# A vision block on eight cores: FFN bias preset by VectorE, output bias and norms on GpSimd, five taps on TensorE

### What does this kernel compute?

```python
# per image: x [64, 64, 64 channels] -> h [4096 tokens, 256]
y = depthwise_conv3x3(x, conv_w) + conv_b
y = y @ proj_w.T + proj_b
y = gelu(y)
h = y * rsqrt(mean(y*y) + 1e-4) * norm_w              # "z" is y * norm_w in the kernel

xn = layernorm(h)                                     # no gain
q, k, v = xn @ Wq + bq, xn @ Wk + bk, xn @ Wv + bv    # 16 heads of 16
q, k = softmax(q, over the 16), softmax(k, over the 16)
ctx = k.T @ v                                         # per head, over all 4096 tokens
h = h + ((q @ ctx) / (q . sum(k)) + q) @ Wo + bo

xn = layernorm(h)
f = gelu((layernorm(xn) * g1 + b_ln1) @ ternary(w1).T + b1)       # 256 -> 1024
h = h + (layernorm(f) * g2 + b_ln2) @ ternary(w2).T + b2          # 1024 -> 256
```

### What does the change do?

1. **FFN bias.** `up` loses its fifth product. Before each `up`, VectorE copies the bias row (broadcast over all partitions, `b1_bc`) into the PSUM bank (`preset`, 32 times, 128 x 512 fp32) and the four products accumulate onto it. `high_b1`, `low_b1` and the bias rows go; `add_b1` becomes one full-height instruction a half instead of two single rows. `fold_b1` is done earlier, among the keys.
2. **Output product.** The bias product (L429, 16 of them) goes, and VectorE's `split_out_bias`. GpSimd adds bo to z_own (`add_bo`, 8 times, 128 x 512), and `add_h` waits for that.
3. **Norm of z.** Tiles 2 and 3 of each block go from ScalarE to GpSimd (`NORM_Z = "AAPP"`, 16 of 32), and with them `epsilons`, the negation of the mean and `split_vectors` go from VectorE to GpSimd.
4. **Loads.** x's first rows are SyncE's first issue. Columns and the projection's bias are issued from ScalarE. bo and b1 come broadcast to all partitions.
5. **Taps.** `PE_TAPS = (0, 9, 5, 5, 5)`: two taps more for each of blocks 2, 3 and 4.
6. **Start.** 20 fp16 products of zeros (256 columns) open TensorE's list (`warm_up`). The identity is built first; mask, ones and sel come in a later group of constants. A Gelu of one column comes ahead of the first `gelu_g`.
7. All four lists are in a new order; the last of each is kept but for a few places.

```diff
-PE_TAPS = (0, 9, 3, 3, 3)
+PE_TAPS = (0, 9, 5, 5, 5)
+WARM = 20
+NORM_Z = "AAPP"
...
-                load(cols[:], cols_in, "cols_in")
                 load_x(0)
                 load(proj[:], proj_in, "proj_in")
-                load(brow[0:1, :], rows_in_, "rows_in")
                 load_x(1)
...
+                def warm_up():
+                    pe.wait_ge(S["zeros_done"], 1)
+                    for _ in range(WARM):
+                        mm(psX[1][:, 0:D], zeros[:, 0:P], zeros[:], start=True, stop=True)
...
-                        ins = mm(psK[j][:, u * D:(u + 1) * D], unit_rows[:], out_bias[:], start=False, stop=True, skip_group_check=True)
...
-                    need(pe, S[free], count)
-                    ps = psP[s % 2]
+                    pe.wait_ge(S["preset_done"], 2 * T * m + s + 1)
-                    mm(ps[:], unit_rows[:], b1_rows[:, n], start=False, stop=True).then_inc(S["f1_done"], 1)
...
+                def load_columns():
+                    act.dma_start(cols[:], cols_in).then_inc(S["cols_in"], 16)
+                    act.dma_start(brow[0:1, :], rows_in_).then_inc(S["rows_in"], 16)
...
+                def epsilons(a):
+                    pool.wait_ge(S["ssq_done"], 2 * a + 2)
+                    ts(smA[:, a, 0, :], ssq[:, a % 2, :], 1.0 / D, TOK_EPS, ALU.mult, ALU.add)
+                    ts(smA[:, a, 1, :], ssq[:, a % 2, :], LN_EPS / (D * XS * XS), ...)
...
+                def add_bo(a):
+                    pool.wait_ge(S["hw_done"], a + 1)
+                    tt(part, part, bo_bc.unsqueeze(1).to_broadcast([P, 2, D]), ALU.add).then_inc(S["hb_done"], 1)
+                def norm_z(a, t):
+                    pool.wait_ge(S["shiftA_done"], a + 1)
+                    need(pool, S["m_done"], 2 * (a - XR + 1))
+                    ts(xs[:, a % XR, t, 0:D - 1], src, smA[:, a, 3, t:t + 1], smA[:, a, 5, t:t + 1], ALU.mult, ALU.add)
...
+                def preset(m, s, free, count):
+                    if m == 0:
+                        dve.wait_ge(S["b1_added"], 2)
+                    need(dve, S[free], count)
+                    half = s // T
+                    copy(psP[s % 2][:], b1_bc[:, half * HALF:(half + 1) * HALF]).then_inc(S["preset_done"], 1)
```

More of the change, by code:

```diff
@@ L999, in _ @@
                 high_x2(2, 1)
+                gelu_g(1, 7)
                 square_g(1, 7)
+                high_g(1, 2)
+                high_g(1, 3)
+                gelu_g(2, 0)
                 high_g(1, 4)
-                gelu_g(2, 0)
+                gelu_g(2, 1)
                 square_g(2, 0)
-                gelu_g(2, 1)
                 square_g(2, 1)
@@ L1230, in _ @@
                 normalise(0, 0)
+                norm_z(4, 2)
+                norm_z(4, 3)
                 normalise(0, 1)
+                normalise(1, 0)
+                epsilons(5)
                 weigh(6, 0)
+                normalise(1, 1)
                 power_z(5)
+                mean_z(5)
+                norm_z(5, 2)
+                norm_z(5, 3)
+                normalise(2, 0)
+                epsilons(6)
+                normalise(2, 1)
                 weigh(6, 1)
-                mean_z(5)
@@ L1236, in _ @@
-                normalise(1, 0)
-                normalise(1, 1)
+                epsilons(7)
                 weigh(7, 0)
@@ L1281, in _ @@
                 norm_h2(0, 3)
+                weigh_h(6)
+                residual(0)
                 add_q(2, 0)
-                residual(0)
                 add_q(2, 1)
+                add_bo(6)
                 residual(1)
+                normalise(11, 0)
                 power_h2(1)
@@ L1662, in _ @@
+                shift(2, 0)
+                head_sums(1)
                 stats_z(5, 0)
-                invert_sums(0)
-                compare()
+                shift(2, 1)
+                low_xT(3, 0)
+                low_xT(3, 1)
+                invert_sums(1)
                 stats_z(5, 1)
-                epsilons(5)
+                under(0)
                 gather_z(5)
-                low_xT(3, 0)
-                top(2, 1)
+                top(3, 0)
+                low_xT(4, 0)
                 variance_z(5)
-                low_xT(3, 1)
@@ new lines, in _ @@
+                invert_den(2, 1)
+                invert_den(2, 2)
+                divide(2, 1)
+                divide(2, 2)
+                low_x2(0, 0)
+                invert_den(2, 3)
+                low_x2(0, 1)
+                divide(2, 3)
+                head_sums(11)
+                add_h(1, 0)
+                preset(0, 2, "g_done", 1)
+                stats_h2(1, 0)
+                preset(0, 3, "g_done", 2)
+                add_h(1, 1)
+                stats_h2(1, 1)
+                preset(0, 4, "g_done", 3)
@@ L1800, in _ @@
+                gather_h2(1)
+                invert_sums(11)
+                preset(0, 5, "g_done", 4)
                 variance_h2(1)
+                preset(0, 6, "g_done", 5)
+                low_g(0, 0)
+                low_g(0, 1)
+                low_g(0, 2)
                 add_h(2, 0)
+                preset(0, 7, "g_done", 6)
+                stats_h2(2, 0)
+                preset(1, 0, "g_done", 7)
+                add_h(2, 1)
+                low_g(0, 3)
+                stats_h2(2, 1)
@@ L1880, in _ @@
                 low_g(3, 6)
+                low_g(3, 7)
                 scale_out(2, 3)
[L1882 removed]
                 center_out(3, 0)
```

931 lines of the change are left out of this document (459 added, 472 removed).

### What did one profiled run look like?

One profiled execution on the slowest core, in us unless ns is written; L12 is line 12 of the kernel. 1 busy time (PEld: TensorE's weight loads), 2 busy tenths in 40 slices (PEclk: granted clock), 3 DMA queues, 4 the chain that ended last, 5 costly groups with the idle time before them and its releaser, 6 DMA issues. The chain is left out here.

```text
span 250.6 us, 4229 instructions; the slowest of 8 cores (248.0 to 250.6 us)
## 1 busy us (share of the span) xinstructions
PE 220.9 (88%) x1434; PEld 165.7 (66%) x1434; DVE 184.6 (74%) x405; ACT 153.2 (61%) x350; POOL 126.3 (50%) x160
## 2 busy tenths in 40 slices
PE   0798388586989999999989989999999999999990
PEld 0653246355867887887778866679677767768780
DVE  0718999979999999998989987274447733744485
ACT  2446389959989561200433156697589497887850
POOL 6029385625686596946651889704620570034040
PEclk9999889779999999999999999999999999999998
DMA  5990000000000000000000000000002000101013
GB/s 105 322 374 14 0 5 0 1 0 0 3 0 4 1 0 3 0 0 0 3 0 3 1 0 0 3 0 0 3 1 84 3 0 0 46 0 46 1 67 101
DMA packets 4255, 7.47 MB, mean 30 GB/s; under 512 B 517, under 2 KB 2952, under 8 KB 3978
## 3 DMA queue, kind: packets, MB, share of 16 engines
q1 hardware_dynamic: 4234, 7.21, 8.8%
HBM read 5.11 MB, written 2.10 MB: 29 GB/s over the span
## 5 line engine op out<-in xcount | busy, mean ns | idle before, releaser
L1544 DVE SCALAR_TENSOR_TENSOR e_keys<-psX,g2c,xs 128x512 f16<-128x512 f32 x32 | 23.8, 748 | 23.9 <-ACT xs L821 23.7
L450 PE MATMUL psP<-w1T,xs 128*128 128x512 f16 x128 | 32.9, 379 | 0.0
L337 PE MATMUL psM<-xs,e_keys 128*128 128x256 f32 x128 | 30.4, 384 | 1.7 <-POOL e_keys L1098 1.7
L467 PE MATMUL psM<-w2T,xs 128*128 128x256 f16 x128 | 29.5, 273 | 0.0
L328 PE MATMUL psK<-wqk_hi,xT_hi 128*128 128x256 f16 x96 | 26.7, 278 | 3.2 <-DVE xT_lo L1397 2.9
L467 PE MATMUL psM<-w2T,e_keys 128*128 128x256 f16 x128 | 29.5, 272 | 0.0
L337 PEld LDWEIGHTS psM<-xs,e_keys 128*128 128x128 f32 x128 | 23.3, 190 | 6.4 <-POOL e_keys L1098 3.7
L328 PE MATMUL psK<-wqk_hi,xT_lo 128*128 128x256 f16 x96 | 26.8, 279 | 0.0
L328 PE MATMUL psK<-wqk_lo,xT_hi 128*128 128x256 f16 x96 | 26.7, 279 | 0.0
L821 ACT ACTIVATE xs<-psX,g2c 128x512 f16<-128x512 f32 x32 | 21.7, 683 | 7.0 <-PE psX L457 7.0
L808 ACT ACTIVATE late<-psP,gelu_scale 128x512 f32<-128x512 f32 x32 | 21.8, 683 | 6.4 <-PE psP L451 6.2
(11 more groups left out here) (166 smaller groups left out, 539.2 us busy)
## 6 DMA issues: line engine op xcount, KB each, us to landing
late<-in_w SPq DMA_DIRECT2D x2, 1024.0 KB, 9.4
out<-y SPq DMA_DIRECT2D x6, 256.0 KB, 2.1
xpad<-in_x SPq DMA_DIRECT2D x3, 264.0 KB, 6.5
late<-in_wqk SPq DMA_DIRECT2D x1, 512.0 KB, 6.9
out<-y SPq DMA_DIRECT2D x4, 128.0 KB, 1.8
late<-in_last SPq DMA_DIRECT2D x1, 384.0 KB, 7.9
xpad<-in_x SPq DMA_DIRECT2D x1, 330.0 KB, 6.3
bc<-in_bc SPq DMA_DIRECT2D x2, 128.0 KB, 6.4
```

The costliest lines, as they stand in the source:

```text
L337: ins = mm(psM[0][:, h * D:(h + 1) * D], e_keys[:, a % ER, t, h * P:(h + 1) * P], xs[:, a % XR, t, :], start=(a == 0 and t == 0 and h == 0 ...
L450: mm(ps[:], xa[:, h, t * P:(t + 1) * P], w1T[:, h, n], start=(k == 0 and xa is x2T_hi[m % 2]), stop=False)
L467: ins = mm(psM[t // 2][:, (t % 2) * D:(t % 2 + 1) * D], ga[:, c % HB, t * P:(t + 1) * P], w2T[:, c, :], start=(c == 0 and t % 2 == 0 and g ...
L1544: stt(g_lo[:, c % HB, :], psX[c % 2][:], g2c[:, c:c + 1], g_hi[:, c % HB, :], ALU.mult, ALU.subtract).then_inc(S["glo_done"], 1)
```

### What were the times without the change?

| | us |
|---|---|
| median of 3 runs (251.85 to 252.75) | 252.45 |
| the profiled execution | 252.29 |
| its span on the slowest core, core 4 (others 248.0 to 249.9) | 250.6 |
| TensorE (PE) busy | 220.9 (88%) |
| VectorE (DVE) busy | 184.6 (74%) |
| ScalarE (ACT) busy | 153.2 (61%) |
| GpSimd (POOL) busy | 126.3 (50%) |

### What was expected?

VectorE was taken to bound 20 to 61.3 us, both VectorE and TensorE near full to 152.8, TensorE alone to 244.9. Terms -7.3 - 1.5 - 5.4 = -14.2 from 252.29 gave 238.1, said as 238.0; range 230 to 246.

### Faster or slower?

Faster: a run takes 5.1% less time than it did.

The changed kernel takes **239.83 us** (median of 4 runs, 238.09 to 240.02) against 252.3 for the kernel before, run beside it; the ratio is 0.9491, 95% interval 0.9443 to 0.9538. Forecast were 238.0 and 230 to 246. The profiled execution took 239.87 us, with a span of 238.1 on core 1, the slowest. Some executions of any version fall into a slower state of the chip; all medians, ranges and ratios here leave those out.

What follows compares the result with a forecast made beforehand.

Steps and rivals of the forecast that it cites:

- Beginning: Before 20 us: x lands 0.4 us earlier, warm-up gives faster first taps, projection and first GELU come some 2.5 us earlier.
- Front: Stage from 20 us to block 2's last logits at 61.3: ends near 54, minus 7.3 us, bounds minus 11 and minus 2.
- 36.6 us from 15.5: not before 52 ... I take 54: GpSimd's work up to block 2's logits, started at 15.5 us, ends no earlier than 52; with waits, 54 was taken.
- The floor: Earliest end of GpSimd's work up to block 2's logits: 36.6 us of work from 15.5, so not before 52.
- GpSimd takes over the front: Rival, chance 0.17: eight norms on GpSimd each hold a VectorE instruction 0.62 us, middle gives nothing; total 245 us.
- the 5.1 us counted as taken off VectorE: Between 20 and 61.3 us: six taps at 0.85 us each leave VectorE, 5.1 us less work.
- Clock: Between 20 and 61.3 us: TensorE saves some 3.5 us if its clock stays at the upper level.
- Middle: Stage from 61.3 us to the first up at 152.8: minus 1.5 us, bounds plus 2 and minus 4.
- FFN: First up to last down: 7.9 us of bias products removed, 2.5 of waits added; minus 5.4, bounds 0 and 8.
- the count of late pairs: Between first up and last down: all 16 pairs of ups wait 0.15 us each for presets, 2.5 us in sum.
- a bank's turn: One PSUM bank's cycle of up, GELU, its sum, preset and three hand-offs between first up and last down: 2.6 us.
- The slow rival (257): Rival, chance 0.05: presets waiting in VectorE's in-order queue bound the stage from first up to last down; total 257 us.

Runs made afterwards that it cites:

- the fastest: The changed kernel with GpSimd's weigh(0, .) back ahead of centre_weights and all of z's norm back on ScalarE: 234.25 us, ratio 0.9277.

### Why was the prediction nearly right, step by step?

**Beginning: right, and too cautious.** The first GELU was forecast near 15 us and stood at 13.1. Taps at the upper level were forecast at 0.21 us a piece and took 0.24. What was missed is the transfer: x was given 0.4 us for its earlier issue and gained more in flight, 2.2 us between the slowest cores of the two profiles (6.3 and 4.1). Either edit, taken back alone, costs about 2 us. The Trainium skill, TensorE: Matmul & The Clock Gate (Part 1), has the throttled state as the default and activity as what releases it; the run without the warm-up (0.48 us a piece at first, on one core 0.40 still in the next twelve) agrees.

**Front: the term that was mis-sized.** Forecast -7.3, measured -3.9 on the slowest core. The term is "36.6 us from 15.5: not before 52 ... I take 54". Its size in work was fair: on cores 0 and 2 the logits end at 52.8 and 52.4. Two things that it left out are what the other cores show.

First, the start. The floor began at 15.5 us, the first `weigh` as soon as its GELU allows; in the new list both halves of `centre_weights` stand ahead of it, where one did before, and their load is there only between 11.4 and 16.9 us depending on the core. The prediction costed the instructions that were added to GpSimd, not what stands ahead of them. Before, on core 4, the wait for this load ended long before the GELU at 17.43. Cores 3 and 6 have the late load and the upper clock level throughout the front; they end at 54.6 and 54.4, some 2 us later.

Second, the clock, below: 2.9 us on core 1.

Moving half of the norm cost 3.0 us against leaving it on ScalarE, so this part of the change is a loss; together with the queue 5.6. The rival "GpSimd takes over the front", given 0.17, is right that this work on GpSimd is paid for; its price per norm is not what the taps show: it has each of eight norms hold a VectorE instruction for its 0.62 us, 5 us together, and without the norms the nine taps on core 4 are shorter by 0.8 in all. Its 245 assumed that 5.3 us of the front and the middle's 1.5 would go; 3.4 of the front went, on core 1, and the clock had a part in them.

The price of meeting GpSimd is seen in single rows: a tap that started 0.02 us after a `weigh` of 1.27 us took 1.79 us, and the statistics of VectorE, which read one tensor, took 0.75 for two beside another `weigh` (18.59), less than twice their mean of 0.41. The Trainium skill, GPSIMD Engine Reference (Key points), names as contending the VectorE instructions with two SBUF inputs; the rows agree. The count of taps fell from 15 to 9, but their mean rose from 0.85 to 1.12 us: of the 5.1 us counted as taken off VectorE 12.7 - 10.1 = 2.6 came.

**Clock.** The forecast assumed that TensorE would keep its upper level in the front and so save 3.5 us. On core 1 it did not:

```profile
43.40:53.60 10.20, 8.93 (x41) 6.81 (x42) 8.11 (x20) 5.74 (x17) 6.75 (x18) 0.50 0.01 2
84.30:87.70 3.40, 3.40 (x15) 3.12 (x14) 3.28 (x11) 1.82 (x3) 2.55 (x4) 0.50 0.00 0
```

These are two stretches at 1.2 GHz on that core in the changed kernel. Core 3 has the upper level throughout its front:

```profile
20.00:57.40 37.40, 29.46 (x188) 19.72 (x189) 34.66 (x83) 27.57 (x73) 34.57 (x58) 1.00 0.11 46
```

Its load landed 0.7 us later than core 1's (15.55 and 14.84), and yet its logits end 2.9 us earlier and its first `up` comes 2.9 us earlier. So the 10.2 us at the lower level cost core 1 at least 2.9 us, most of the 3.5 that the forecast counted on. What made the clock fall is open: TensorE waited as much on core 3 just before, 1.8 us busy of the 5 from 40 to 45 against 1.7 on core 1. The ranking of the versions goes with the clock too: means of 0.955 to 0.968 with three taps (243.3 us), 0.992 to 0.998 in the fastest (234.25 us). Which is cause and which effect in that ranking, the runs do not separate: gaps of TensorE come with the lower level, and the lower level makes the next gap.

**Middle.** Forecast -1.5, measured -2.6 by the boundaries and -0.4 like for like. Why the gain is small stays open. GpSimd's eight norms in this stage are not the reason: with all of them back on ScalarE the middle takes 88.3 us on every core, against 87.6 to 88.8 here. The cores at 88.8 are 1, 3, 6 and 7, where the clock falls for a stretch near 84 us; the others lie near 87.6.

**FFN: right size by the boundaries, too pessimistic in its parts.** Forecast -5.4 as -7.9 of products plus 2.5 of hand-off waits; measured -6.0, or -8.2 on the same work. By the window the products gave all that was counted and the waits did not come (TensorE idle 0.04 us, where about 3 was forecast). The preset was put at 0.66 us and took 0.69, so the step that failed is the count of late pairs. The 2.2 us of other work at one tight place of the list were taken for every pair. On average two ups come every 86.1 / 16 = 5.4 us, and a bank's turn needs 2.6. In the order of time:

```profile
175.33 0.69 DVE L1518 COPY psP<-b_bc 128x512 f32<-128x512 f32 x1 [0.30 <-ACT late L819]
...
176.69 0.69 ACT L819 ACTIVATE late<-psP,gelu_scale 128x512 f32<-128x512 f32 x1
...
176.93 1.03 PE L454 MATMUL psP<-w1T,xs 128*128 128x512 f16 x4
...
177.50 0.69 DVE L1518 COPY psP<-b_bc 128x512 f32<-128x512 f32 x1
...
179.10 1.03 PE L454 MATMUL psP<-w1T,xs 128*128 128x512 f16 x4
```

The presets end at 176.02 and 178.19, each 0.9 us ahead of its `up`. The slow rival (257) did not come. With each preset doubled the FFN grew by 10.6 us where VectorE's work alone asks for 1.3, so the rival's mechanism, the hand-off, is real and only one more copy per `up` away.

**Sum.** The front fell short by 3.4, the middle beat its term by 1.1 and the FFN by 0.6: 238.1 + 1.7 = 239.8. That the total came so close is partly luck, two errors against each other: a gain in the front that did not come on the slowest core, and 2.5 us of waits that did not come either.

### What carries over to other kernels?

When work moves to an idle engine, cost the queue as well as the work: write down what stands ahead of the first critical instruction and when its load lands on the slowest core, since a step upstream that got faster uncovers that wait. An engine at 50% on average may be full in the one stage that matters; undoing relocated parts singly showed here one that cost 3 us inside a change that gained 12.5. Look at all cores, not only at the slowest: the difference between two cores that run the same list told the load's part from the clock's. A bias put into PSUM by an engine with slack was all but free here, but the slack of the stage is no safe measure for it: with the copies doubled VectorE was still idle for 9.3 us, and TensorE waited for it. A tight hand-off in a list should be charged only as often as the list has it.

### What did the runs show of the hardware that was not expected?

- A 330 KB load issued first landed 3.1 to 4.1 us after its issue on the eight cores; with a 15 KB load of columns issued 0.45 us ahead on the same queue it took 3.7 to 6.6 us (4.1 to 6.3 in the kernel before). The small load's own time, on the slowest cores, went the other way: 2.1 us first on SyncE's queue, 4.3 on ScalarE's beside the large one.
- Two cores with the same program and nearly the same gap of TensorE: one kept the upper level, the other spent 10.2 us at 1.2 GHz and was 2.9 us later.
- One and the same load (query and key weights) was seen by GpSimd between 11.4 and 16.9 us on the eight cores of one execution, with the same program on each.
- Taps of 512 columns with two SBUF inputs: 0.71 us alone, 1.79 beside a GpSimd product of 1.27, though it started 0.02 us after it.
- Products of zeros bring TensorE to its upper level: 20 of them, 0.22 us each, 4.45 us long, ended 0.03 us before the first taps, which ran at 0.27 us a piece and the next at 0.24. With 1.57 us of nothing between the zeros and the taps it was 0.49.
